# Rounding constant off by ScalarE, fp4 sizes ahead of rounding, normalise ahead of sums: one change in five stages of an eight-layer kernel

## The chip, the cores and the metric

The kernel runs as one program on one core of a Trainium2 chip. The metric is its device time in microseconds: 2191.97, the median of 3 runs (2181.08 to 2193.73). The engines are PE (TensorE), DVE (VectorE), ACT (ScalarE), POOL (GpSimd) and SP, which issues DMAs. PEld is TensorE's loading of weights.

## The reference, cut to what matters

Eight layers, each added to x of 16 batches x 256 tokens x 256 numbers, each behind a layer norm without weights. Three kinds matter here.

```python
def act_quant(x):                      # one-bit stage, L0 ffn
    scale = 127.0 / jnp.clip(jnp.max(jnp.abs(x), axis=-1, keepdims=True), 1e-05)
    return jnp.clip(jnp.round(x * scale), -128, 127) / scale
...
h = bit_linear(x, w1)                  # 256 -> 1024, weights rounded to -1, 0, 1
h = depthwise_conv1d(h.transpose(0, 2, 1), conv_w, conv_b)
h = jax.nn.silu(h.transpose(0, 2, 1))
return bit_linear(h, w2)               # 1024 -> 256, h through act_quant again
...
scores = jnp.einsum('bhqd,bhkd->bhqk', qh, kh) * scale   # attention: 16 heads, 77 keys
attn = jax.nn.softmax(scores, axis=-1)                   # L1, L2 (masked) and L3
...
def fp4_quant_dequant(x):              # fp4 stage, L2 ffn: blocks of 16 numbers
    scale = jnp.maximum(jnp.max(jnp.abs(xb), axis=-1, keepdims=True) / 6.0, 1e-12)
    idx = jnp.searchsorted(_MID, jnp.abs(xb / scale))    # to 0, .5, 1, 1.5, 2, 3, 4, 6
    return _GRID[idx] * jnp.sign(xb) * scale
gate, y = fp4_linear(x, w_gate), fp4_linear(x, w_up)     # 256 -> 704, both sides quantised
return fp4_linear(jax.nn.silu(gate) * y, w_down)
```

## The kernel before

x stays in SBUF as 32 tiles of 128 tokens (`x_resid`), two tiles (TB = 2) to a batch b. The eight layers run one after the other, each as a block of five engine programs that are tied by counting semaphores. Within a layer every engine walks over the batches in a fixed order written out by hand in a function `step(b, p)`; p is the parity for double buffers. `batches` calls it: the first two batches and the last ones are unrolled, the middle is a loop over pairs. One step works on several batches at once (b + 2 is normalised while b + 1 is multiplied and b - 1 leaves), so the order of calls inside `step` is the order in which an engine meets its waits. Nothing on an engine overtakes.

**One-bit stage (`bit_ffn`, 224 to 504 us).** Rounding is done by adding the constant MAGIC = 1.5 x 2^23 and taking it off again. ACT turns hidden activations of a batch from PSUM with scale and MAGIC into `hm` (`round_h`, L728, 128x1024, float32), POOL takes MAGIC off and writes `hq` in bf16 (`magic_off`, L781), TensorE turns it (`back`), ACT copies that to `hqt` (`keep_back`, L735) and TensorE multiplies by w2 (`out`). `hm` and `hq` exist once per tile t. DVE does the convolution (`conv`, two passes, L663 and L667), the row maxima of h (`amax_h`), the quantisation of the next batch's x (`quantise_x`: L629, L631, L633, L634 on the sizes, L643 and L647 on the numbers) and the low part of x (`xt_low`, L653), for which ACT writes the high part (L757). ACT also does bias and centre tap (`centre`, L717), SiLU (L722) and the normalisation (`act_xn`, L849).

**Attention (`attention`, L1 504 to 770, L2 1040 to 1369, L3 1690 to 1975 us).** A batch has 4 units n of 128 queries x 8 heads x 77 keys. TensorE scores; DVE takes the maxima (L1180) and the difference (L1186, not for unit 1); ACT takes the exponential (L1299, for unit 1 with bias and sum, L1306); `sums` on DVE adds up (L1192) and inverts (L1197); `scale` on POOL multiplies (L1427, L1429); TensorE turns the result (L1028) and attends. `norm.dve_xn` (L858, two instructions of 128x256) normalises batch b + 2 once POOL has the root (L836), and TensorE turns it (L866) ahead of attending. In L2 each batch first gets four rows gathered by POOL's DMA and added by DVE (`combine`, L1215).

**Fp4 stage (`fp4_ffn`, 1369 to 1690 us).** Six pieces of weights, each batch's x and each batch's two units of h pass through the same steps, `Fp4Item`: `amax` (DVE, L2335), `scale` (DVE, L2339), `recip` (DVE, L2343), `divide` (POOL, L2347), `size` (ACT, L2351), `magic` (DVE, L2355), `round` (DVE, L2359, reads two SBUF tensors), `finish` (POOL: take off, L2364, and multiply, L2367). DVE works in slots: `slot(new, old)` does the head of one item and the tail of the item before it. For h the slot begins with gate x up (L2573). TensorE then turns xq (`turn`, L2485) and hq (`turn_h`, L2505), multiplies x by the gate and up weights (`gate_up`, three products each for high and low parts) and h by the down weights (`down`, L2513). `w_high` and `w_low` split the turned weights, `x_high` and `xt_low` (L2562) x.

## Time and profile before

| | us |
|---|---|
| runs (3) | 2181.08, 2191.97, 2193.73 |
| the profiled execution | 2192.13 |
| its span, first to last instruction | 2190.4 |
| mean granted TensorE clock | 0.924 of full |
| busy over the span: PE, DVE, ACT, POOL | 1786.7, 1663.3, 1139.3, 974.9 |

The profile takes one execution. Busy time by stage shows which engine is full where; the groups by line show the mean length of one instruction; the timeline shows instructions in order, neighbours of one line merged, with the idle time before them and what ended it. An instruction that waits for something other than a semaphore shows no idle time: it starts and lasts longer.

### The profile page before, as it was taken

Reading aid. Unit: us, or ns where it says so; the run is one execution under the profiler, and the core shown is the slowest. Engines: PE = TensorE matmul, PEld = TensorE weight load, DVE = VectorE, ACT = ScalarE, POOL = GpSimd, SP = SyncE. Lnnn points to the kernel's source line nnn. Section 1 sums busy time; section 2 is a strip of 40 time slices with the busy share of each in tenths; the row PEclk is TensorE's granted clock in tenths of the full one; section 3 lists DMA queues with packets and bytes.
Section 4 is the critical chain, followed back from the end, with each engine's and each line's share of the span. In section 5 each row is a group of like instructions: output and inputs, shape, how many; then the busy total and the mean of one; then the engine's idle time right before and its main releaser. Section 6 shows DMA issues by size and latency. Waiting matters only on the chain. (4 is left out here: it accounts for less than half of the span.)

```text
span 2190.4 us, 41537 instructions
## 1 busy us (share of the span) xinstructions
PE 1786.7 (82%) x12330; PEld 1484.3 (68%) x12330; DVE 1663.3 (76%) x3870; ACT 1139.3 (52%) x2912; POOL 974.9 (45%) x1161
## 2 busy tenths in 40 slices
PE   6997567677888889898678777388888788888999
PEld 4776456665666579897455555278777566668998
DVE  3555899976999778554788886677776699977776
ACT  2332577764666644465355555233333466655555
POOL 0000233224566457200667774677776365642221
PEclk7999698878999979999799999589999899999999
DMA  6001970002000012355100000000000100000000
GB/s 183 1 0 32 386 249 0 0 0 73 1 0 0 0 68 71 114 179 167 33 27 26 28 26 10 20 1 0 0 0 0 39 1 0 0 0 11 24 19 24
DMA packets 90091, 99.40 MB, mean 45 GB/s; under 512 B 6193, under 2 KB 85125, under 8 KB 89989
## 3 DMA queue, kind: packets, MB, share of 16 engines
q1 hardware_dynamic: 83845, 81.38, 11.4%
q0 software_dynamic: 6144, 16.79, 2.4%
q8 instruction: 49, 0.80, 0.2%
q14 instruction: 53, 0.43, 0.1%
HBM read 39.95 MB, written 58.20 MB: 45 GB/s over the span
## 5 line engine op out<-in xcount | busy, mean ns | idle before, releaser
L1427 POOL TENSOR_TENSOR L_prob<-L_raw,L_inv 128x512 f32<-128x512 f32 x192 | 205.9, 1073 | 232.3 <-DVE L_inv L1197 231.7
L1329 ACT ACTIVATE L_pt<-ps 128x512 f32<-128x512 f32 x192 | 114.8, 598 | 149.3 <-PE ps L1028 145.1
L1180 DVE TENSOR_REDUCE L_neg_max<-ps 128x8 f32<-128x616 f32 x192 | 152.3, 793 | 43.3 <-PE ps L1012 42.9
L2288 ACT ACTIVATE L3f_act<-ps,expert_b 128x256 f32<-128x256 f32 x256 | 107.5, 471 | 84.0 <-PE ps L84 84.0
L84 PE MATMUL ps<-L3f_xt_hi,L3f_w_hi 128*128 128x256 f32 x512 | 149.1, 291 | 0.0
L1306 ACT ACTIVATE L_raw<-ps,L_neg_max 128x77 f32<-128x77 f32 x384 | 118.7, 336 | 56.7 <-DVE L_neg_max L1180 56.4
L84 PE MATMUL ps<-L3f_xt_lo,L3f_w_hi 128*128 128x256 f32 x512 | 145.1, 283 | 0.0
L84 PE MATMUL ps<-L3f_xt_hi,L3f_w_lo 128*128 128x256 f32 x512 | 145.0, 283 | 0.0
L1028 PE MATMUL ps<-ident,L_prob 128*128 128x128 f32 x768 | 129.4, 292 | 2.5 <-ACT L_pt L1332 2.5
L1438 POOL DMA_INDIRECT w_ffn<-slots,slot_at x64 | 63.8, 997 | 143.6 <-POOLq L135 132.8
L781 POOL TENSOR_TENSOR L0f_hq<-L0f_h_magic,L0f_magic 128x1024 bf16<-128x1024 f32 x32 | 60.6, 1893 | 146.8 <-ACT L0f_h_magic L728 146.8
L1186 DVE TENSOR_TENSOR L_raw<-ps,L_neg_max 128x616 f32<-128x616 f32 x144 | 115.1, 799 | 7.3
L1047 PE MATMUL ps<-w_att,L_rep 128*104 128x256 f32 (+1 forms) x384 | 101.3, 409 | 21.3 <-ACT L_pt L1329 21.3
L1299 ACT ACTIVATE L_raw<-L_raw 128x616 f32<-128x616 f32 x144 | 102.8, 714 | 26.9 <-DVE L_raw L1186 26.9
L1192 DVE TENSOR_REDUCE L_total<-L_raw 128x8 f32<-128x616 f32 x144 | 112.8, 784 | 0.5 <-ACT L_raw L1299 0.5
L2225 DVE SCALAR_TENSOR_TENSOR L3f_acc<-L3f_act,L3f_gates,L3f_acc 128x512 f32<-128x512 f32 x112 | 84.1, 751 | 35.7 <-ACT L3f_act L2288 33.4
L1028 PEld LDWEIGHTS ps<-ident,L_prob 128*128 128x128 f32 x768 | 83.0, 144 | 39.4 <-issue 36.0
L84 PE MATMUL ps<-L2f_w_gu_hi,L2f_xt_hi 128*128 128x352 f32 x256 | 90.0, 352 | 18.2 <-DVE L2f_xt_lo L2562 14.2
L1012 PE MATMUL ps<-L_k_diag_hi,L_qt_hi 64*128 64x308 f32 x384 | 81.7, 421 | 27.2 <-DVE L_qt_lo L1152 23.5
L1047 PEld LDWEIGHTS ps<-w_att,L_rep 128*104 128x104 f32 (+1 forms) x384 | 68.7, 189 | 45.2 <-ACT L_pt L1329 25.8
L1012 PEld LDWEIGHTS ps<-L_k_diag_hi,L_qt_hi 64*128 64x128 f32 x384 | 37.4, 191 | 90.6 <-issue 72.5
L84 PEld LDWEIGHTS ps<-L3f_xt_lo,L3f_w_hi 128*128 128x128 f32 x512 | 98.7, 193 | 0.0
(396 smaller groups left out, 6521.5 us busy)
## 6 DMA issues: line engine op xcount, KB each, us to landing
slots<-zero_rows SPq DMA_DIRECT2D x6, 5760.0 KB, 36.0
w_ffn<-slots SPq DMA_DIRECT2D x39, 256.0 KB, 2.7
slots<-w_ffn SPq DMA_DIRECT2D x39, 256.0 KB, 2.2
out_x<-x_resid SPq DMA_DIRECT2D x16, 256.0 KB, 2.1
x_resid<-in_x SPq DMA_DIRECT2D x1, 3072.0 KB, 21.9
w_ffn<-in_w_t SPq DMA_DIRECT2D x2, 1024.0 KB, 6.8
w_ffn<-in_expert_w SPq DMA_DIRECT2D x2, 1024.0 KB, 6.6
ctx_t<-in_ctx_t SPq DMA_DIRECT2D x1, 1232.0 KB, 5.6
```

Source lines behind the costliest of these rows:

```text
L84: last = pe.matmul(out, lhs[a], rhs[b], start=start and i == 0, stop=stop and i == 2)
L1012: last = pe.matmul(c.ps[:, bank, 0:QUAD], qt[a][rows, p, m, t * P:(t + 1) * P], k_diag[b_][rows, p, m, :, :], start=not masked and i == 0, ...
L1028: last = pe.transpose(c.ps[:, PT_BANK + n % 2, i * P:(i + 1) * P], prob[:, n, i * P:(i + 1) * P], c.ident[:, :])
L1047: last = pe.matmul(c.ps[0:rows, PT_BANK + 1, part * D:(part + 1) * D], st[:, p, k, :], wv[:, k, :], start=k == 0, stop=k == KC - 1)
L1180: v.tensor_reduce(nm, sc, X_AXIS, ALU.max, negate=True).then_inc(maxed, 1)
L1186: v.tensor_tensor(raw[:, n, :].rearrange("p (q h s) -> p q h s", q=2, s=S2), sc, nm.unsqueeze(3).broadcast_to([P, 2, HC // 2, S2]), ALU.ad ...
L1192: v.tensor_reduce(total[:, p, n, :], raw[:, n, :].rearrange("p (h s) -> p h s", s=S2), X_AXIS, ALU.add).then_inc(summed, 1)
L1299: a.activation(raw[:, n, :], raw[:, n, :], ACT.Exp).then_inc(exped, 1)
L1306: last = a.activation(raw[:, n, h * S2:(h + 1) * S2], c.ps[:, bank, col:col + S2], ACT.Exp, bias=neg_max[:, p, n, h:h + 1], accum_out=tota ...
L1329: a.activation(pt[:, m, :, t * P:(t + 1) * P], c.ps[:, PT_BANK + n % 2, :].rearrange("p (i s) -> p i s", i=NP), ACT.Copy).then_inc(pt_done, 1)
L1427: g_.tensor_tensor(prob[:, n, 0:HC * C64].rearrange("p (h s) -> p h s", s=C64), src[:, :, 0:C64], by.broadcast_to([P, HC, C64]), ALU.mult)
L2288: a.activation(act[:, e % 4, o, :], c.ps[:, O_BANK + e % 4, o * S:(o + 1) * S], ACT.Gelu, bias=c.expert_b[:, e, o:o + 1]).then_inc(act_don ...
```

## The change

In `bit_ffn` the subtraction of MAGIC goes from POOL to ACT, as an ACTIVATE with a bias of -MAGIC from a second column of `magic`; `magic_off(e, 0)` stands at k == 2 ahead of the normalisation, `magic_off(e, 1)` ahead of `keep_back(e, 0)`. In `attention` DVE normalises batch b + 2 ahead of `sums(f, q, 0)`, where f = b + 1. In `fp4_ffn` a slot takes the new item's maximum, then the old one's magic, the new one's scale and reciprocal, and the old one's rounding last; x is quantised two batches ahead in place of one (its statistics three), the last weight piece is finished in step 0, TensorE turns x(b + 1) right behind its first `gate_up`, and the orders of ACT and POOL follow. `batches` gets `ahead`, which unrolls four batches at the end in place of two.

```diff
-def batches(eng, step, lead, tail=0):
-
-
-    last = B - 2
+def batches(eng, step, lead, tail=0, ahead=2):
+
+
+    last = B - ahead - ahead % 2
...
+
+            def magic_off(b, t):
+                a.wait_ge(rounded, upto(b, TB, t + 1))
+                if second(b, 1):
+                    a.wait_ge(back_banked, upto(b - 1, TB, t + 1))
+                a.activation(hq[:, t, :], hm[:, t, :], ACT.Identity, bias=magic[:, 1:2]).then_inc(hq_done, 1)
 
...
+                    if k == 2 and exists(e):
+                        magic_off(e, 0)
                     if k == 2 and exists(b + 2):
                         norm.act_xn(a, b + 2, p, lambda a: a.wait_ge(norm.turned, upto(b, 1)))
...
+                    magic_off(e, 1)
                     keep_back(e, 0)
...
-            def magic_off(b, t):
-                g.wait_ge(rounded, upto(b, TB, t + 1))
-                if second(b, 1):
-                    g.wait_ge(back_banked, upto(b - 1, TB, t + 1))
-                g.tensor_tensor(hq[:, t, :], hm[:, t, :], magic[:, :].broadcast_to([P, HID]), ALU.subtract).then_inc(hq_done, 1)
-
             def step(b, p):
                 if exists(b + 2):
                     norm.pool_rstd(g, b + 2, p)
-                if exists(b - 1):
-                    magic_off(b - 1, 0)
-                    magic_off(b - 1, 1)
...
                     v.tensor_tensor(rows, rows, c.ps[:, O_BANK, :].rearrange("p (t d) -> p t d", t=TB), ALU.add).then_inc(x_done, 1)
-                if exists(f):
-                    sums(f, q, 0)
                 if exists(g):
                     norm.dve_xn(v, g, p, lambda v: v.wait_ge(norm.turned, upto(b, 1)))
                 if exists(f):
+                    sums(f, q, 0)
                     max_shift(f, q, 2)
                     keep_tail(f, q)
                     sums(f, q, 1)
...
             def step(b, p):
                 e = b - 1
+                if exists(b):
+                    gate_up(b, p, 0)
+                if exists(b + 1):
+                    turn(b + 1, 1 - p)
                 if isinstance(b, int) and b == 1:
                     pe.wait_ge(w_dn_done, DN_LOADS)
-                if exists(b):
-                    gate_up(b, p, 0)
-                if isinstance(b, int) and b == 0:
-                    for i in range(GU_LOADS, GU_LOADS + DN_LOADS):
-                        turn_w(i)
                 if exists(e):
                     turn_h(e, 0)
                 if exists(b - 2):
                     down(b - 2, 1)
                 if exists(b):
                     gate_up(b, p, 1)
+                if isinstance(b, int) and b == 0:
+                    for i in range(GU_LOADS, GU_LOADS + DN_LOADS):
+                        turn_w(i)
                 if exists(e):
                     turn_h(e, 1)
-                if exists(b + 1):
-                    turn(b + 1, 1 - p)
-                if exists(e):
                     down(e, 0)
 
...
                         v.wait_ge(up_banked, upto(new.b, U, u + 1))
                         v.tensor_tensor(halves(h[:, u, :]), halves(sil[:, u, :]), c.ps[:, GU_BANK + 2:GU_BANK + 4, 0:HALF],
                                         ALU.mult).then_inc(h_done, 1)
-                    elif new.per == len(PIECES):
-                        if new.j >= 2:
-                            v.wait_ge(w_scaled, new.j - 1)
-                    else:
+                        v.wait_ge(h_done, upto(new.b, U, u + 1))
+                    elif new.per == 1:
                         v.wait_ge(norm.xn_done, upto(new.b, TB))
-                        if second(new.b, 1):
-                            v.wait_ge(xq_done, upto(new.b - 1, 1))
+                    new.amax(v)
                 if old is not None:
                     old.magic(v)
                 if new is not None:
                     if new.per == U:
-                        v.wait_ge(h_done, upto(new.b, U, new.j + 1))
-                    new.amax(v)
+                        before(v, hq_done, new.b, U, new.j, U)
+                    elif new.per == 1:
+                        if second(new.b, 1):
+                            v.wait_ge(xq_done, upto(new.b - 1, 1))
+                    elif new.j >= 2:
+                        v.wait_ge(w_scaled, new.j - 1)
+                    new.scale(v)
+                    new.recip(v)
                 if old is not None:
                     old.round(v)
-                if new is not None:
-                    if new.per == U:
-                        before(v, hq_done, new.b, U, new.j, U)
-                    new.scale(v)
-                    new.recip(v)
...
+            def unit(b, u):
+                return h_item(b, u) if exists(b) else None
+
+            w = [w_item(i) for i in range(len(PIECES))]
+
             def step(b, p):
-                e, f, g = b - 1, b + 1, b + 2
-
-                def unit(b, u):
-                    return h_item(b, u) if exists(b) else None
-                x_new = x_item(f, 1 - p) if exists(f) else None
-                slot(x_new, unit(e, 1))
+                e, f = b - 1, b + 2
+                x_new = x_item(f, p) if exists(f) else None
+                slot(x_new, w[5] if isinstance(b, int) and b == 0 else unit(e, 1))
                 slot(unit(b, 0), x_new)
-                if exists(g):
-                    norm.dve_stats(v, g, p)
+                if exists(b + 3):
+                    norm.dve_stats(v, b + 3, 1 - p)
+                if exists(b + 1):
+                    xt_low(b + 1, 1 - p)
                 if exists(b - 2):
                     add_y(b - 2)
...
-                if exists(f):
-                    xt_low(f, 1 - p)
...
-            slot(x0, w[1])
+            slot(x[0], w[1])
             norm.dve_stats(v, 1, 1)
-            slot(w[2], x0)
+            slot(w[2], x[0])
             w_low(0)
             w_low(1)
             slot(w[3], w[2])
             w_low(2)
             w_low(3)
-            slot(None, w[3])
+            norm.dve_stats(v, 2, 0)
+            slot(x[1], w[3])
             xt_low(0, 0)
-            for i in range(4, GU_LOADS):
-                w_low(i)
-            slot(w[4], None)
+            w_low(4)
+            w_low(5)
+            slot(w[4], x[1])
+            w_low(6)
+            w_low(7)
             slot(w[5], w[4])
-            slot(None, w[5])
-            batches(v, step, 0, 2)
+            batches(v, step, 0, 2, ahead=3)
 
         @block.scalar
...
-                e, f = b - 1, b + 1
+                e, f = b - 1, b + 2
+                if isinstance(b, int) and b == 0:
+                    w_item(5).size(a)
                 if exists(e):
                     h_item(e, 1).size(a)
                 if exists(b):
                     silu(b, 0)
+                if exists(f):
+                    x_item(f, p).size(a)
+                if exists(b + 1):
+                    x_high(b + 1, 1 - p)
+                if exists(e):
+                    keep_h(e, 0)
+                if exists(b):
+                    silu(b, 1)
+                    h_item(b, 0).size(a)
                 if isinstance(b, int) and b == 0:
                     for i in range(GU_LOADS, GU_LOADS + DN_LOADS):
                         w_high(i)
-                if exists(f):
-                    x_item(f, 1 - p).size(a)
-                if exists(e):
-                    keep_h(e, 0)
-                if exists(b):
-                    h_item(b, 0).size(a)
-                if exists(b):
-                    silu(b, 1)
-                if exists(b + 2):
-                    xn(b + 2, p)
+                if exists(b + 3):
+                    xn(b + 3, 1 - p)
                 if exists(e):
                     keep_h(e, 1)
-                if exists(f):
-                    x_high(f, 1 - p)
...
+                e, f = b - 1, b + 2
                 if exists(f):
-                    x_item(f, 1 - p).divide(g)
+                    x_item(f, p).divide(g)
+                if isinstance(b, int) and b == 0:
+                    finish_w(5)
                 if exists(e):
                     finish_h(e, 1)
                 if exists(b):
                     h_item(b, 0).divide(g)
                 if exists(f):
-                    finish_x(f, 1 - p)
-                if exists(b + 2):
-                    norm.pool_rstd(g, b + 2, p)
+                    finish_x(f, p)
+                if exists(b + 3):
+                    norm.pool_rstd(g, b + 3, 1 - p)
                 if exists(b):
                     h_item(b, 1).divide(g)
                     finish_h(b, 0)
```

## Rows read from the trace of the kernel before

**Rows 1.** Busy time of each engine by stage (windows): start:end, us, PE, PEld, DVE, ACT, POOL, PEclk.
```profile
224.00:504.00 280.00, 187.37 (x1344) 166.22 (x1344) 248.15 (x641) 195.79 (x369) 77.91 (x80) 0.83 0.33 118
504.00:770.00 266.00, 228.13 (x1664) 165.22 (x1664) 230.21 (x464) 168.30 (x523) 148.38 (x208) 0.97 0.06 15
1040.00:1369.00 329.00, 255.40 (x1769) 176.52 (x1767) 262.05 (x520) 163.42 (x516) 214.17 (x268) 0.92 0.09 26
1369.00:1690.00 321.00, 248.85 (x1396) 227.90 (x1396) 238.25 (x422) 115.03 (x175) 226.22 (x206) 0.90 0.01 4
1690.00:1975.00 285.00, 240.03 (x1712) 175.03 (x1712) 235.61 (x473) 172.19 (x528) 154.71 (x214) 0.96 0.03 8
```

**Rows 2.** Bit stage, 224 to 504 us, DVE groups (view by lines): busy us, mean ns, idle before.
```profile
L631 DVE TENSOR_SCALAR L0f_x_amax<-L0f_x_amax 128x2 f32<-128x2 f32 x16 | 22.3, 1394 | 0.6
...
L631 DVE TENSOR_SCALAR L0f_h_amax<-L0f_h_amax 128x1 f32<-128x1 f32 x32 | 4.9, 154 | 1.1
```

**Rows 3.** Bit stage, one batch, all engines (timeline): start us, us, engine, line, tiles, idle before.
```profile
365.38 1.89 POOL L781 TENSOR_TENSOR L0f_hq<-L0f_h_magic,L0f_magic 128x1024 bf16<-128x1024 f32 x1 [1.86 <-ACT L0f_h_magic L728]
...
365.96 1.34 DVE L631 TENSOR_SCALAR L0f_x_amax<-L0f_x_amax 128x2 f32<-128x2 f32 x1
...
369.71 0.60 ACT L757 ACTIVATE L0f_xt_hi<-ps 128x512 fp32r<-128x512 f32 x1 [1.10 <-PE ps L866]
...
370.43 0.69 DVE L653 TENSOR_TENSOR L0f_xt_lo<-ps,L0f_xt_hi 128x512 fp32r<-128x512 f32 x1
```

**Rows 4.** Fp4 stage, ACT groups (view by lines), the nearest forms to the new instruction.
```profile
L2351 ACT ACTIVATE L2f_h_m<-L2f_h_t 128x704 bf16<-128x704 f32 x31 | 24.5, 791 | 75.8 <-POOL L2f_h_t L2347 75.8
...
L2351 ACT ACTIVATE L2f_x_m<-L2f_x_t 128x512 bf16<-128x512 f32 x16 | 10.1, 630 | 29.6 <-POOL L2f_x_t L2347 29.6
```

**Rows 5.** Attention L1, tile L_ln_xn, DVE (view by tile): ns min/median/max, start; who waited.
```profile
L858 DVE TENSOR_SCALAR L_ln_xn<-x_resid,L_ln_mean_var,L_ln_rstd x32: 361/414/1143, 507.3 to 735.4; 128x256 f32 x24, 128x256 f32<-128x256 f32 x8
...
  PE ps L866: 9.8, 13
```

**Rows 6.** Attention L1, one batch, all engines (timeline).
```profile
642.91 0.69 POOL L836 TENSOR_TENSOR L_ln_rstd<-L_ln_var_eps,neg_half 128x2 f32<-128x2 f32 x1
...
643.37 0.68 DVE L1236 TENSOR_TENSOR x_resid<-x_resid,ps 128x512 f32 x1
...
644.96 1.47 DVE L858 TENSOR_SCALAR L_ln_xn<-x_resid,L_ln_mean_var,L_ln_rstd 128x256 f32 x2
...
645.15 1.12 POOL L1427 TENSOR_TENSOR L_prob<-L_raw,L_inv 128x512 f32<-128x512 f32 x1 [1.55 <-DVE L_inv L1197]
```

**Rows 7.** Attention L2, 1100 to 1330 us, PE on tile L_ln_xn (view by tile): idle until.
```profile
  DVE L_ln_xn L858: 29.2, 12
```

**Rows 8.** Attention L2, one batch, all engines (timeline).
```profile
1191.24 2.53 DVE L1215 SCALAR_TENSOR_TENSOR x_resid<-w_ffn,coef,x_resid 128x256 f32<-128x256 f32 x4
...
1191.40 1.18 POOL L1427 TENSOR_TENSOR L_prob<-L_raw,L_inv 128x512 f32<-128x512 f32 x1 [1.36 <-DVE L_inv L1197]
...
1197.50 1.12 POOL L1427 TENSOR_TENSOR L_prob<-L_raw,L_inv 128x512 f32<-128x512 f32 x1 [1.51 <-DVE L_inv L1197]
```

**Rows 9.** Fp4 stage, one batch, all engines (timeline).
```profile
1505.17 1.39 POOL L2367 TENSOR_TENSOR L2f_hq<-L2f_h_t,L2f_h_sc 128x704 f32<-128x704 f32 x1 [0.16 <-POOL L2f_h_t L2364]
...
1505.73 1.58 DVE L2359 SCALAR_TENSOR_TENSOR L2f_h_t<-L2f_h_t,L2f_h_m 128x704 f32<-128x704 f32 x1
...
1508.88 1.52 POOL L2364 TENSOR_TENSOR L2f_h_t<-L2f_h_t,L2f_h_m 128x704 f32<-128x704 f32 x1
...
1515.66 1.06 POOL L2367 TENSOR_TENSOR L2f_xq<-L2f_x_t,L2f_x_sc 128x512 f32<-128x512 f32 x1
...
1522.92 1.50 DVE L2359 SCALAR_TENSOR_TENSOR L2f_h_t<-L2f_h_t,L2f_h_m 128x704 f32<-128x704 f32 x1
```

**Rows 10.** Fp4 stage, POOL at its start (timeline).
```profile
1392.46 1.65 POOL L2367 TENSOR_TENSOR L2f_xq<-L2f_x_t,L2f_x_sc 128x512 f32<-128x512 f32 x1
...
1433.43 1.38 POOL L2347 TENSOR_TENSOR L2f_h_t<-L2f_h,L2f_h_rs 128x704 f32<-128x704 f32 x1 [1.43 <-DVE L2f_h_rs L2343]
```

More of the change, by code:

```diff
@@ L604, in _ @@
             v.memset(ones[:, :], 1.0).then_inc(w_steps, 1)
-            v.memset(magic[:, :], MAGIC).then_inc(w_steps, 1)
+            v.memset(magic[:, 0:1], MAGIC).then_inc(w_steps, 1)
+            v.memset(magic[:, 1:2], -MAGIC).then_inc(w_steps, 1)
             v.wait_ge(*c.loaded[name])
@@ L2702, in _ @@
             w_high(3)
+            xn(1, 1)
             w_item(3).size(a)
             x_high(0, 0)
-            xn(1, 1)
-            for i in range(4, GU_LOADS):
-                w_high(i)
+            w_high(4)
+            w_high(5)
+            xn(2, 0)
+            x_item(1, 1).size(a)
+            w_high(6)
+            w_high(7)
             w_item(4).size(a)
-            w_item(5).size(a)
-            batches(a, step, 0, 2)
+            batches(a, step, 0, 2, ahead=3)
         @block.gpsimd
```

26 lines of the change are left out of this document (13 added, 13 removed).

## The prediction

> **What bounds the kernel now.** I read the busy time by stage first [rows 1]. The change touches five stages: the one-bit stage, the three attentions and the fp4 stage. VectorE (DVE) is the busiest engine in the one-bit stage (248 of 280 us), and in L1 level with TensorE (230 against 228 of 266); in L2's attention and in fp4 nobody is above 0.80. So a removed DVE microsecond counts in the first two kinds, and in the others the question is which chain of waits closes a batch.
>
> Then the groups by line and single batches in order of time, looking for an instruction whose length changes. There is one pattern. In the one-bit stage line 631 on 128x2 numbers takes 1.39 us on average; on 128x1 numbers it takes 0.15 [rows 2]. The batch shows why: POOL's subtraction runs from 365.38 to 367.27, and line 631 starts at 365.96 and ends at 367.30 [rows 3]. The reciprocals and sums do not stretch. In attention the second half of `dve_xn` (line 858) takes 1.14 us in place of 0.41 [rows 5], while POOL's `scale` runs from 645.15 [rows 6]. In fp4 line 2359 (two SBUF inputs) starts at 1505.73 and takes 1.58 us, because POOL's multiplication holds until 1506.56 [rows 9]. It works the other way too: POOL's 128x512 multiplication takes 1.65 us once, 1.06 normally, when line 2359 was already running [rows 9, 10]. So the two engines hold each other back on some SBUF instructions, and whoever comes second waits. The Trainium skill (GPSIMD Engine Reference, Specifications) says it too: their SBUF interfaces are shared, and contended by DVE instructions "with two SBUF inputs" or in a two-port mode. The trace agrees with it, and by that rule the moved rounding of fp4, which has two SBUF inputs, speaks against this change (below).
>
> **One-bit stage: the subtraction goes from POOL to ACT.** Two 1.89 us POOL instructions a batch go, and with them DVE's loss on line 631: 1.39 - 0.15 = 1.24 us a batch [rows 2]. Two ACT instructions come. ACT has none from SBUF on 1024 columns; the nearest are 128x704 in 0.79 and 128x512 in 0.63 us [rows 4], so 0.84 ns a column, 1.06 us at 1024. With a pointer bias I take 1.05 us from start to start (bounds 0.9 and 1.2). The Trainium skill (ScalarE: Activation LUTs, What ACT_TABLE_LOAD costs) has 280 + 0.833 N ns with a pointer bias and 93 ns overlap, an estimate of 1.04 us from its page; the sum would be the same. ACT is busy 196 of 280 us, so 16 x 2 x 1.05 = 34 us fit as a total, but not where they are put. `magic_off(e, 0)` comes directly ahead of the normalisation and of `xt_hi`, for which DVE's `xt_low` waits. Before, ACT idled 1.10 us in front of `xt_hi`, because DVE was late by its stall [rows 3]. The stall goes (-1.2 on DVE), the idle time goes too, and 1.05 us of work fills it: `xt_lo` starts at about 370.3 in place of 370.43. I take 0.15 us a batch, 2 us in all (bounds: gain 0.4 a batch or 6 us; loss 4 us, if ACT takes 1.2 each). The second subtraction stands behind the last SiLU, ahead of `keep_back`; the next thing ACT does after that is to wait for TensorE's next pair of hidden blocks (part of ACT's 84 idle us, 280 - 196), and that wait hides it, at 1.05 us a batch if the cover went. The extra memset costs 0.06 us once.
>
> **Attention: normalise ahead of sums.** After the residual add (ends 644.05) DVE first did sums(f, 0), which released POOL's scale at 645.15, which then held line 858. In the new order 858 comes first: rstd is done at 643.60 [rows 6], before the add is, so there is no new wait, and POOL is idle. 858 costs 2 x 0.41 less overlap, 0.73 us shorter a batch. Behind it sums(f, 0) and POOL's scale start 0.75 later; TensorE needs that unit only in the next step. How much of 0.73 arrives? TensorE waited for 858 9.8 us in 13 places: 0.75 a batch at most [rows 5]. Once that wait is gone it is on its own loop (scores, turn, attend, queries, then `q_low`). I take 0.45 us a batch, between the bounds, 15 batches, 6.5 us in L1 and the same in L3, whose rows repeat it (bounds 0 and 0.73 a batch: 0 to 11 each).
>
> L2 differs: TensorE waits 29.2 / 12 = 2.4 us a batch for 858 [rows 7], and the normalisation comes 1.6 earlier (0.73 and the sums ahead of it). But a batch there is closed by POOL and DVE: scale 3 at 1191.40 beside four combine instructions of two SBUF inputs (2.53 us), then statistics, rstd, sums, scale 0 at 1197.50 [rows 8]. The normalisation now lies in that chain (+0.75), and combine can start some 1.2 earlier, where it meets more of POOL's work. Net -0.45 in this batch; I take 0.33, 5 us in all (bounds: +0.75 a batch, 11 us slower, if combine gains nothing; -1.6, 24 us faster, if all arrives).
>
> **Fp4: sizes ahead of rounding, tokens further ahead.** A batch takes 1522.92 - 1505.73 = 17.2 us [rows 9]. TensorE is busy 249 us in the stage [rows 1], 15.5 a batch with the weights' share, so I put its floor at 15.0; in every batch it waits for xq and for `xt_lo`. Both waits go, since x is a step further ahead. Then POOL and DVE close the batch. Followed from POOL's division of unit 1 (start 0), with POOL instructions of 1.38, 1.52 and 1.39 us for a unit and about 1.06 to 1.17 for x [rows 9, 10]: division, then subtraction and multiplication of unit 0, end 4.4. DVE's magic slips in between them, but its scale meets the multiplication and waits to 4.4; reciprocal 4.8. Now the round (1.58 less the 0.83 that it was held, about 0.8; two SBUF inputs) stands directly behind the reciprocal and is running when POOL wants to divide x: POOL starts at 5.6, and with unit 1's two instructions ends at 9.6. Scale, reciprocal, round of x: 10.7; division of unit 0: 12.1. DVE: variance, `xt_low`, add, h, maximum, magic, scale, reciprocal, round, 4.7 together: next start at 16.8. So 0.4 us a batch, 5 us in 13 to 15 batches (bounds: 2.2, where TensorE's 15.0 closes it; -2.0, where three rounds at 0.7, 0.5 and 0.7 are added to the chain and nothing is saved). At the start POOL's first division of a batch's second unit was at 1433.43 [rows 10], 64 us into the stage. There the slots are a chain: POOL's division, ACT's size, then on DVE magic, the next maximum (about 0.9), the round (0.8), scale, reciprocal, next division. The maximum now runs while DVE waits for ACT, and the round comes after the reciprocal. About 0.9 us a slot over eight slots, and token batch 1 fills POOL's idle time: I come to 1424.7, 9 us earlier (bounds 0 and 14).
>
> **Sum.** 2 + 6.5 + 5 + 6.5 + 14 = 34 us. The profiled execution took 2192.13 us, of which the span is 2190.4; it is within 0.2 of the median of the runs, 2191.97. So 2192 - 34 = 2158 us.
>
> **Rivals.** *A, as above*, 2158, own range 2140 to 2172: chance 0.48.
> *B, the shared access frees more*: fp4 falls to TensorE's 15.0 us (2.2 x 15 = 33, with 9 at the start 42) and attention keeps most of 0.73: 2192 - 2 - 9 - 5 - 42 - 9 = 2125. For it: DVE and POOL each have 80 to 95 us free in fp4 [rows 1]. Against it: they wait in turn. 0.14.
> *C, the time is given back*: the attentions stay on TensorE's loop, ACT closes the one-bit batch, fp4 has only its start: 2192 - 12 = 2180. For it: in the one-bit stage ACT's new microsecond lands exactly in the gap. 0.26.
> *D, slower, by one mechanism*: the round behind the reciprocal keeps POOL from dividing, three times a batch, 2.0 us. For it: the 1.65 us row. Against it: before, the round stood in front of the reciprocal at full length, 1.50 and 1.58 us in the two batches shown [rows 9]. Priced alone: fp4 +2.0 x 16 = 32, start gains nothing, the other stages -20: 2204. It decides from 1.3 us a batch (20 / 15). 0.12. By the skill's rule named above this is the expected outcome of that move; my chain has the hold in it and still comes out shorter.
>
> **Numbers.** About 1% is what a measurement of this kernel tells from no change: 2170 and 2214 are the borders. A is nearly all faster, B faster, C within, D mostly within: faster 0.60, same 0.33, slower 0.07. The range takes in A and B's price and C, and leaves out D and the ends: 2124 to 2188.
>
> **What would show it.** Line 631 on 128x2 at 0.17 us or less, new ACT instructions at 1.1 to 1.2 us, no idle time ahead of `xt_hi`, a batch 0.15 shorter; line 858 at 0.41 in both halves and batches of 14.7 in L1 and L3 (now (735.4 - 507.3) / 15 = 15.2 [rows 5]), 0.3 shorter in L2; in fp4 POOL's divisions stretched by 0.5 to 0.7, no TensorE wait for `xt_lo`, 16.8 a batch. A fp4 batch over 17.2, or attention batches unchanged at 15.2, make it wrong.

## The result: 2119.7 us, a gain twice the forecast

| | before | after |
|---|---|---|
| median of the runs | 2189.35 us (2181.08 to 2193.73, 4 runs) | 2119.69 us (2117.83 to 2122.66, 4 runs) |
| profiled execution | 2192.13 us | 2122.66 us |
| its span, mean granted clock | 2190.4 us, 0.924 | 2120.9 us, 0.938 |

The ratio is 0.9687, 95% interval [0.9654, 0.9721]: 68.5 us off 2189.35. The forecast was 34 us, and 2119.7 is 4 us below the lower end of its range. The direction was right; the sizes were too small, above all in fp4.

Busy time by stage, in the view by windows of the changed kernel (start and end, length, then PE, PEld, DVE, ACT, POOL, clock). The stretches are the one-bit stage, L1's attention and fp4; [rows 1] has them of before.

```profile
211.00:495.00 284.00, 173.52 (x1346) 156.13 (x1346) 239.77 (x653) 226.42 (x401) 17.33 (x48) 0.87 0.37 129
495.00:753.00 258.00, 225.16 (x1664) 165.90 (x1664) 220.52 (x465) 166.03 (x523) 146.01 (x208) 0.96 0.06 16
1347.00:1652.00 305.00, 255.66 (x1455) 235.55 (x1456) 252.08 (x433) 118.39 (x181) 259.17 (x211) 0.93 0.02 5
```

The one-bit stage has POOL nearly empty (17 us in place of 78) and ACT at 226 in place of 196. In fp4 TensorE is now busy 256 of 305 us, in the windows of before 249 of 321. Lengths from the first to the last instruction that names a tile of the stage, before and after: one-bit 292.1 and 284.2, fp4 336.1 and 300.0. The three attentions, each from the end of the feed-forward stage before it to the start of the next: L1 266.7 and 257.8, L2 339.8 and 335.5, L3 267.6 and 256.4. Such a length differs between executions of one kernel: a second profile of the changed kernel has 260.7, 336.9 and 256.3.

**One-bit.** Line 631 of before is 632 now; the views of that line and of one batch:

```profile
L632 DVE TENSOR_SCALAR L0f_h_amax<-L0f_h_amax x32: 153/154/155, 250.6 to 486.2; 128x1 f32<-128x1 f32 x32
L632 DVE TENSOR_SCALAR L0f_x_amax<-L0f_x_amax x16: 168/169/171, 228.4 to 455.1; 128x2 f32<-128x2 f32 x16
```

```profile
363.46 1.16 ACT L736 ACTIVATE L0f_hq<-L0f_h_magic,L0f_magic 128x1024 bf16<-128x1024 f32 x1
...
364.50 1.10 ACT L850 ACTIVATE L0f_ln_xn<-x_resid,L0f_ln_shift,L0f_ln_rstd 128x256 f32 x2
...
365.49 0.60 ACT L766 ACTIVATE L0f_xt_hi<-ps 128x512 fp32r<-128x512 f32 x1
...
366.20 0.69 DVE L654 TENSOR_TENSOR L0f_xt_lo<-ps,L0f_xt_hi 128x512 fp32r<-128x512 f32 x1 [1.25 <-ACT L0f_xt_hi L766]
```

Line 632 on 128x2 takes 0.17 us, never more, where [rows 2] has 1.39 on average. The new ACT instruction takes 1.16, the normalisation and `xt_hi` come behind it, and VectorE now stands idle 1.25 us until ACT's `xt_hi`: the wait has changed sides, from ACT waiting for VectorE [rows 3]. ACT's next instruction starts 1.04 us behind the new one, as the 1.05 of the forecast had it.

**Attention.** Line 858 of before is 859 now. By source, all 96 of the three attentions, in ns:

```profile
L859 DVE TENSOR_SCALAR L_ln_xn<-x_resid,L_ln_mean_var,L_ln_rstd x96: 398/406/415, 498.7 to 1869.0; 128x256 f32<-128x256 f32 x48, 128x256 f32 x48
```

None is above 0.42 us; [rows 5] has up to 1.14. A batch, from one `xt_lo` of attention to the next, ten in the middle of each stage: L1 15.03 before, 14.36 after; L2 19.24 and 18.95; L3 15.02 and 14.34.

**Fp4.** One batch in order of time, POOL and DVE alone, from POOL's division of unit 1 to the next one, and the first rows of the batch behind it. It answers to [rows 9].

```profile
1447.37 1.91 POOL L2347 TENSOR_TENSOR L2f_h_t<-L2f_h,L2f_h_rs 128x704 f32<-128x704 f32 x1 [0.31 <-DVE L2f_h_rs L2343]
...
1449.24 1.53 POOL L2364 TENSOR_TENSOR L2f_h_t<-L2f_h_t,L2f_h_m 128x704 f32<-128x704 f32 x1
...
1450.85 1.39 POOL L2367 TENSOR_TENSOR L2f_hq<-L2f_h_t,L2f_h_sc 128x704 f32<-128x704 f32 x1
1450.90 1.38 DVE L2339 TENSOR_SCALAR L2f_x_sc<-L2f_x_am 128x32 f32<-128x32 f32 x1
...
1452.58 0.83 DVE L2359 SCALAR_TENSOR_TENSOR L2f_h_t<-L2f_h_t,L2f_h_m 128x704 f32<-128x704 f32 x1
1452.74 1.57 POOL L2347 TENSOR_TENSOR L2f_x_t<-L2f_ln_xn,L2f_x_rs 128x512 f32<-128x512 f32 x1 [0.50 <-DVE L2f_x_rs L2343]
...
1455.87 0.17 DVE L2339 TENSOR_SCALAR L2f_h_sc<-L2f_h_am 128x44 f32<-128x44 f32 x1
...
1455.98 1.39 POOL L2367 TENSOR_TENSOR L2f_hq<-L2f_h_t,L2f_h_sc 128x704 f32<-128x704 f32 x1 [0.18 <-POOL L2f_h_t L2364]
...
1456.42 1.49 DVE L2359 SCALAR_TENSOR_TENSOR L2f_x_t<-L2f_x_t,L2f_x_m 128x512 f32<-128x512 f32 x1
...
1457.33 1.84 POOL L2347 TENSOR_TENSOR L2f_h_t<-L2f_h,L2f_h_rs 128x704 f32<-128x704 f32 x1
...
1457.84 0.74 DVE L824 BATCH_NORM_STATS2 L2f_ln_stats<-x_resid 128x6 f32 x2
...
1463.02 1.91 POOL L2347 TENSOR_TENSOR L2f_h_t<-L2f_h,L2f_h_rs 128x704 f32<-128x704 f32 x1 [0.31 <-DVE L2f_h_rs L2343]
...
1466.55 0.17 DVE L2339 TENSOR_SCALAR L2f_x_sc<-L2f_x_am 128x32 f32<-128x32 f32 x1
...
1467.02 1.70 DVE L2359 SCALAR_TENSOR_TENSOR L2f_h_t<-L2f_h_t,L2f_h_m 128x704 f32<-128x704 f32 x1
...
1467.93 1.71 POOL L2347 TENSOR_TENSOR L2f_x_t<-L2f_ln_xn,L2f_x_rs 128x512 f32<-128x512 f32 x1
```

This batch takes 1463.02 - 1447.37 = 15.65 us, the next 15.20, and so on in turn: 15.43 on average, against 17.2 before and 16.8 in the forecast. TensorE no longer waits for x: in six batches of before it waited 7.1 us for `xt_lo` and 5.5 us for xq, in six of after for neither. POOL's divisions are stretched, as expected, by the round that runs when they want to start: 1.91 in place of 1.39 for a unit, 1.57 in place of 1.06 for x. Two rows matter for what follows: the scale of x (1450.90) meets POOL's multiplication and takes 1.38 us; the scale of unit 0 (1455.87) begins 0.11 us ahead of the multiplication (1455.98) and takes 0.17. In the next batch both scales take 0.17. A scale that slips in does not take the hold away, it passes it on: the round behind it (1456.42, 1467.02) takes 1.49 and 1.70 us where a free one takes 0.63 and 0.83. But the reciprocal is out in time, and POOL's division starts as soon as its multiplication ends (1467.93), not 0.50 us behind it (1452.74).

The second token batch's gate_up starts 50.6 us after the first fp4 instruction, before 64.7: the start of the stage gives 14.1 us. From there to the last down, 271.4 us are 249.4: 22 us for 14 to 15 batches. The forecast had another mark for the start, POOL's first division of a batch's second unit, at 1433.43 before [rows 10]. It is now here:

```profile
1401.67 1.39 POOL L2347 TENSOR_TENSOR L2f_h_t<-L2f_h,L2f_h_rs 128x704 f32<-128x704 f32 x1
```

The stage begins at 1369.66 before and 1347.63 after, so this division comes 63.8 and 54.0 us into it: 9.7 us earlier. By that mark the same 36 us divide into 9.7 at the start and 26.1 in the fifteen batches from there (255.8 and 229.7 us). The two marks differ because x is now quantised a batch further ahead, and gate_up follows it.

### The profile page after: what moved, and what is told of

It is laid out like the page before. It is cut to its first block and busy times, and to the rows that moved or that the text cites. A ratio compares the mean times of both kernels' runs of the same rounds, so it can differ in the third digit from the quotient of the medians.

```text
span 2120.9 us, 41454 instructions
## 1 busy us (share of the span) xinstructions
PE 1752.9 (83%) x12330; PEld 1465.3 (69%) x12330; DVE 1618.8 (76%) x3871; ACT 1162.0 (55%) x2944; POOL 931.8 (44%) x1129
## 5 line engine op out<-in xcount | busy, mean ns | idle before, releaser
L1438 POOL DMA_INDIRECT w_ffn<-slots,slot_at x64 | 63.8, 997 | 143.6 <-POOLq L135 132.9
L1048 PE MATMUL ps<-w_att,L_rep 128*104 128x256 f32 (+1 forms) x384 | 96.8, 395 | 22.0 <-ACT L_pt L1329 22.0
L837 POOL TENSOR_TENSOR L0f_ln_rstd<-L0f_ln_var_eps,neg_half 128x2 f32<-128x2 f32 x16 | 11.1, 696 | 231.9 <-DVE L0f_ln_var_eps L831 231.9
L84 PEld LDWEIGHTS ps<-L3f_xt_hi,L3f_w_hi 128*128 128x128 f32 x512 | 98.6, 193 | 0.0
L84 PEld LDWEIGHTS ps<-L3f_xt_hi,L3f_w_lo 128*128 128x128 f32 x512 | 98.5, 192 | 0.0
```

The costliest lines, as they stand in the source:

```text
L84: last = pe.matmul(out, lhs[a], rhs[b], start=start and i == 0, stop=stop and i == 2)
L1048: last = pe.matmul(c.ps[0:rows, PT_BANK + 1, part * D:(part + 1) * D], st[:, p, k, :], wv[:, k, :], start=k == 0, stop=k == KC - 1)
```

## The experiments

Differences are the ratio to the kernel before, run in turn with it on the same chip, times its median there (2186.9, 2186.6, 2186.3 and 2185.8 in the four groups). The changed kernel, run again in the third group, stands at 0.9695 [0.9680, 0.9710], 66.7 us.

### One part at a time

The one-bit part alone. The edit, in short (with the memset and the counts that go with it):

```diff
 (scalar)
+                    if k == 2 and exists(e):
+                        magic_off(e, 0)
...
                 if exists(e):
+                    magic_off(e, 1)
                     keep_back(e, 0)
 (gpsimd)
-                if exists(b - 1):
-                    magic_off(b - 1, 0)
-                    magic_off(b - 1, 1)
```

> The kernel before with the one-bit part alone. If the stage's 7.9 us (from the first TensorE-side start of the stage to its end, after against before) belong to this part and the parts don't act on each other: 7 to 9 us faster than before, about 2181, 15.5 us a batch. If part of it came from elsewhere (the clock, or what the stage ahead leaves behind): the 2 us of the forecast, about 2187.

Measured: 2181.18 us, ratio 0.9977 [0.9966, 0.9988], 5.0 us faster (2.6 to 7.4): above my 2 us and below the 7.9 that the two traces differ by. The other profiles show that such a pair is not enough. The stage's length, first to last instruction, is 292.1 us in the first profile of before, but 288.9, 287.5 and 287.7 in the three kernels of this group that leave the one-bit stage as it was. With the part in it: 284.2 (after), 285.3 here, and 281.9 to 285.3 in the six later kernels that have it unchanged; the mean of these eight is 284.0, that of the four without it 289.0 (288.0 without the first profile). So the part brings 4 to 5 us by the stage and 5.0 by the runs, and about 3 us of the 7.9 belong to the one execution. The granted clock alone does not explain them. Here is the end of the stage in the view by windows, of the kernel before, of the one with fp4 alone changed, and of the one with the slot order alone (below):

```profile
450.00:495.00 45.00, 31.92 (x223) 27.84 (x222) 32.78 (x79) 28.15 (x52) 11.36 (x6) 0.77 0.00 1
```

```profile
450.00:495.00 45.00, 28.05 (x222) 24.55 (x223) 29.50 (x73) 28.07 (x49) 12.96 (x7) 0.87 0.00 1
```

```profile
450.00:495.00 45.00, 30.05 (x222) 25.98 (x223) 28.89 (x72) 27.46 (x47) 12.37 (x7) 0.79 0.00 1
```

The clock was 0.77, 0.87 and 0.79 with the same code, and the stage 292.1, 287.5 and 287.7 us: the third has nearly the low clock of the first and the length of the second. What stretched the first profile stays open.

The attention part alone:

```diff
-                if exists(f):
-                    sums(f, q, 0)
                 if exists(g):
                     norm.dve_xn(v, g, p, ...)
                 if exists(f):
+                    sums(f, q, 0)
                     max_shift(f, q, 2)
```

> The kernel before with the attention part alone (normalisation ahead of the first sums, in L1, L2 and L3). Parts independent: 8.9 + 4.3 + 11.2 = 24 us faster, about 2165, with batches of 14.4 in L1 and L3. If TensorE's own loop closes these batches, as forecast: 18 us faster or less, about 2171, batches of 14.6.

Measured: 2165.61 us, ratio 0.9895 [0.9876, 0.9914], 23.0 us faster. L1's batches 14.37 us, L2's 19.00, L3's 14.35 (before 15.03, 19.24, 15.02). So the first theory holds: the parts are independent, and more arrives than TensorE's own loop should have let through.

The fp4 part alone (all of it: slot order, token batches two ahead, the lists of the other engines):

```diff
-                x_new = x_item(f, 1 - p) if exists(f) else None    # f = b + 1
+                x_new = x_item(f, p) if exists(f) else None        # f = b + 2
...
-            batches(v, step, 0, 2)
+            batches(v, step, 0, 2, ahead=3)
```

> The kernel before with the whole fp4 part alone. Parts independent: 36 us faster, about 2153, of it 14 at the start of the stage and 1.6 in each of 13 batches. If L2's attention hands fp4 a different start, or L3 takes something back: 25 to 32 us.

Measured: 2151.85 us, ratio 0.9836 [0.9817, 0.9854], 35.9 us faster; the stage takes 301.3 us. The three parts alone add to 63.9 us, the whole is 66.7 and 68.5 in two measurements: they add, within what was measured. The question is fp4: 36 us where I had 14.

### Fp4: the slot order and the tokens further ahead

The slot order alone, on the kernel before. The edit, without the waits, which move along with the maximum and the scale:

```diff
+                    new.amax(v)
                 if old is not None:
                     old.magic(v)
                 if new is not None:
...
-                    new.amax(v)
-                if old is not None:
-                    old.round(v)
-                if new is not None:
...
                     new.scale(v)
                     new.recip(v)
+                if old is not None:
+                    old.round(v)
```

> The kernel before with only the new order inside a slot of fp4 (maximum, magic, scale, reciprocal, round); token batches stay one ahead and the lists of the other engines stay. Theory 1, the chain of POOL and DVE closes the batch and the order inside the slot shortens it: 15 to 24 us faster, 16.0 to 16.4 a batch. Theory 2, TensorE's waits for xq and xt_lo (5.5 and 7.1 us in six batches of before, 2.1 a batch) close it, and only x further ahead takes them away: 0 to 6 us faster, still 17 a batch, most of that at the start of the stage.

Measured: 2171.89 us, ratio 0.9927 [0.9912, 0.9943], 16.0 us faster, with 4.2 us of it at the start (gate_up of batch 1 after 60.5 us in place of 64.7) and batches of 16.04 and 16.72 in turn, 16.4 on average. Theory 1. By the forecast's mark the start gives 5.1 us and the fifteen batches 10.4.

The other half: the changed kernel with the slot order put back (the same edit the other way).

> The changed kernel with the order inside a fp4 slot put back (magic, maximum, round, scale, reciprocal), token batches still two ahead, the other lists as changed. Theory 1, the two halves of the fp4 part add (the slot order alone gave 0.8 a batch and 4 us at the start, 16 us): this one loses 16 us of the 67 that the changed kernel gains, 2135, batches of 16.2. Theory 2, each half alone removes the same wait: it stays within 5 us of the changed kernel, about 2120.

Measured: 2149.18 us, ratio 0.9835 [0.9819, 0.9850]: 36.1 us faster than before and 31 slower than the changed kernel. Both theories miss. The batches take 17.01 and 17.11 us, so that tokens further ahead alone take only 0.14 us off a batch, but 9.6 us off the start (55.1 us in place of 64.7). Slot order alone 0.8 a batch, tokens alone 0.14, together 1.8: they need each other. By the forecast's mark it is 5.2 us in the fifteen batches beside the 10.4 of the slot order, and 26.1 together. At the start they simply add, 4.2 + 9.6 = 13.8 of 14.1, or 5.1 + 4.7 = 9.8 of 9.7 by the forecast's mark. "Tokens alone" is here all of the fp4 part but the slot order, the lists of the other engines too.

Why the old order stays at 17, in one batch of this kernel in order of time:

```profile
1476.28 1.39 POOL L2367 TENSOR_TENSOR L2f_hq<-L2f_h_t,L2f_h_sc 128x704 f32<-128x704 f32 x1 [0.16 <-POOL L2f_h_t L2364]
...
1476.84 1.57 DVE L2359 SCALAR_TENSOR_TENSOR L2f_h_t<-L2f_h_t,L2f_h_m 128x704 f32<-128x704 f32 x1
...
1478.33 0.17 DVE L2339 TENSOR_SCALAR L2f_x_sc<-L2f_x_am 128x32 f32<-128x32 f32 x1
...
1478.97 1.06 POOL L2347 TENSOR_TENSOR L2f_x_t<-L2f_ln_xn,L2f_x_rs 128x512 f32<-128x512 f32 x1 [1.30 <-DVE L2f_x_rs L2343]
```

The round of the old unit (line 2359, 1476.84) runs into POOL's multiplication (1476.28 to 1477.67) and takes 1.57 us; scale and reciprocal stand behind it, and POOL, done at 1477.67, waits for them 1.3 us. In the changed order the scale pays that wait (1450.90, 1.38 us), the reciprocal follows, and the round takes 0.83 while POOL starts its division beside it; or the scale slips in front, and then the round pays, with the reciprocal already out.

### Does the place of the round matter, or that the sizes are early?

The changed kernel with scale and reciprocal ahead of the magic too, so the round is no longer directly behind the reciprocal:

```diff
                     new.scale(v)
                     new.recip(v)
                 if old is not None:
+                    old.magic(v)
                     old.round(v)
```

> The changed kernel with scale and reciprocal of the new unit ahead of the old unit's magic too (maximum, scale, reciprocal, magic, round). Theory 1: the divisions are released without waiting for ScalarE's size, the POOL chain gets shorter and TensorE's 15.0 us closes the batch in place of 15.43: 3 to 7 us faster than the changed kernel, about 2115. Theory 2: the magic and round come later by what scale waits for POOL (up to 1.4 us a slot), POOL's subtraction waits for them, and the batch gets longer: 5 to 15 us slower, about 2130.

Measured: 2152.98 us, ratio 0.9845 [0.9828, 0.9861]: 33 us slower than the changed kernel. Theory 2, at over twice its price. Batches of 17.15 and 17.68. One of them:

```profile
1474.34 1.39 POOL L2347 TENSOR_TENSOR L2f_h_t<-L2f_h,L2f_h_rs 128x704 f32<-128x704 f32 x1 [1.28 <-DVE L2f_h_rs L2343]
...
1474.49 1.99 DVE L2359 SCALAR_TENSOR_TENSOR L2f_h_t<-L2f_h_t,L2f_h_m 128x704 f32<-128x704 f32 x1
...
1478.25 1.39 POOL L2367 TENSOR_TENSOR L2f_hq<-L2f_h_t,L2f_h_sc 128x704 f32<-128x704 f32 x1 [0.16 <-POOL L2f_h_t L2364]
...
1478.43 1.41 DVE L2355 TENSOR_SCALAR L2f_h_m<-L2f_h_m 128x704 bf16<-128x704 bf16 x1
...
1479.59 1.16 POOL L2347 TENSOR_TENSOR L2f_x_t<-L2f_ln_xn,L2f_x_rs 128x512 f32<-128x512 f32 x1
...
1479.87 1.63 DVE L2359 SCALAR_TENSOR_TENSOR L2f_h_t<-L2f_h_t,L2f_h_m 128x704 f32<-128x704 f32 x1
...
1485.15 1.39 POOL L2347 TENSOR_TENSOR L2f_h_t<-L2f_h,L2f_h_rs 128x704 f32<-128x704 f32 x1 [0.58 <-DVE L2f_h_rs L2343]
...
1485.25 1.84 DVE L2359 SCALAR_TENSOR_TENSOR L2f_x_t<-L2f_x_t,L2f_x_m 128x512 f32<-128x512 f32 x1
```

Here POOL's divisions come first and keep their length (1.39, 1.16, 1.39), and the three rounds that start 0.1 to 0.3 us behind them take 1.99, 1.63 and 1.84 us; the magic at 1478.43 waits too. In the changed kernel, behind a scale that has waited, the round starts 0.16 us ahead of the division (1452.58, 1452.74), keeps its 0.83, and POOL loses 0.52. So the same pair of instructions costs VectorE 0.8 to 1.2 us or POOL 0.3 to 0.5, by which of them starts first. The Trainium skill (SBUF — State Buffer, Who interferes with whom) says that issue order, not op shape, decides who blocks. The traces agree. The 33 us are those of the whole edit, though: it also puts magic behind the scale and its wait for POOL, and no run parts the two.

### What the slipped scales are worth

A memset of 128x128 ahead of the scale of unit 0:

```diff
                         before(v, hq_done, new.b, U, new.j, U)
+                        if new.j == 0:
+                            v.memset(late[:, :], 0.0)
...
                     new.scale(v)
```

> The changed kernel with one memset of 128x128 on VectorE (an estimate of 0.2 us) directly ahead of the scale of unit 0 in every fp4 batch. Theory 1: in the changed kernel that scale slips into the 0.17 us gap between POOL's subtraction and its multiplication, which my forecast had not seen; 0.2 us later it meets the multiplication, waits for its end (1.39 us) and unit 0 is divided about 0.9 us later: batches of 16.0 to 16.4 and 9 to 15 us slower than the changed kernel, about 2131. Theory 2, the gap carries nothing and TensorE or POOL as a whole closes the batch: 0 to 3 us slower, about 2121.

Measured: 2124.25 us, ratio 0.9725 [0.9707, 0.9743], 6.6 to 8 us slower than the changed kernel of the other groups (0.9695 and 0.9687), between the two theories. The memset took 0.17 us and pushed the scale behind the multiplication in every second batch only. So the steady batches of this trace and of the changed kernel are a table: both scales slip (the changed kernel) 15.20; one waits 15.65 to 15.71; both wait, once, 16.05. One row stands against a plain rule by recorded starts: in the other batches this scale starts at 1453.29, 0.03 us behind POOL's multiplication (1453.26, 1.39 us), takes 0.12 and is not held. How close two starts may be is not shown.

So the last run put a memset of 128x256 ahead of both scales:

```diff
                     elif new.per == 1:
...
+                        v.memset(late[:, :], 0.0)
```

> The changed kernel with a memset of 128x256 (0.27 us) ahead of the scale of x and ahead of that of unit 0 in every fp4 batch, so that both meet POOL's multiplication. In e6_gap a batch takes 15.2 us where both slip in ahead of it (the changed kernel's own), 15.65 to 15.71 where one waits and 16.05 in the one batch where both wait. Theory 1, the two waits that my forecast had in every batch are what the changed kernel saves by luck of 0.1 us: all batches 16.05 to 16.2, 8 to 10 us slower than the changed kernel, about 2128; and what is left to my 16.8 (0.6 to 0.75) is not the waits but how I added the chain. Theory 2, both waits cost their full length (1.2 us each): batches of 16.8 as forecast, 18 us slower, 2138.

Measured: 2130.18 us, ratio 0.9747 [0.9733, 0.9761], 11 to 13 us slower than the changed kernel; the steady batches take 16.13 to 16.15 us. Theory 1 by the batch; the total is a little above it. One batch:

```profile
1480.23 1.91 POOL L2347 TENSOR_TENSOR L2f_h_t<-L2f_h,L2f_h_rs 128x704 f32<-128x704 f32 x1 [0.31 <-DVE L2f_h_rs L2343]
...
1483.72 1.39 POOL L2367 TENSOR_TENSOR L2f_hq<-L2f_h_t,L2f_h_sc 128x704 f32<-128x704 f32 x1
...
1484.03 1.11 DVE L2339 TENSOR_SCALAR L2f_x_sc<-L2f_x_am 128x32 f32<-128x32 f32 x1
...
1485.45 0.83 DVE L2359 SCALAR_TENSOR_TENSOR L2f_h_t<-L2f_h_t,L2f_h_m 128x704 f32<-128x704 f32 x1
1485.61 1.58 POOL L2347 TENSOR_TENSOR L2f_x_t<-L2f_ln_xn,L2f_x_rs 128x512 f32<-128x512 f32 x1 [0.51 <-DVE L2f_x_rs L2343]
...
1488.85 1.39 POOL L2367 TENSOR_TENSOR L2f_hq<-L2f_h_t,L2f_h_sc 128x704 f32<-128x704 f32 x1 [0.18 <-POOL L2f_h_t L2364]
...
1489.02 1.27 DVE L2339 TENSOR_SCALAR L2f_h_sc<-L2f_h_am 128x44 f32<-128x44 f32 x1
...
1490.66 0.63 DVE L2359 SCALAR_TENSOR_TENSOR L2f_x_t<-L2f_x_t,L2f_x_m 128x512 f32<-128x512 f32 x1
...
1490.83 1.71 POOL L2347 TENSOR_TENSOR L2f_h_t<-L2f_h,L2f_h_rs 128x704 f32<-128x704 f32 x1 [0.58 <-DVE L2f_h_rs L2343]
...
1491.21 0.74 DVE L824 BATCH_NORM_STATS2 L2f_ln_stats<-x_resid 128x6 f32 x2
...
1492.32 0.24 DVE L831 TENSOR_SCALAR L2f_ln_var_eps<-L2f_ln_mean_var 128x2 f32<-128x2 f32 x1
...
1496.22 0.83 DVE L2359 SCALAR_TENSOR_TENSOR L2f_h_t<-L2f_h_t,L2f_h_m 128x704 f32<-128x704 f32 x1
1496.38 1.91 POOL L2347 TENSOR_TENSOR L2f_h_t<-L2f_h,L2f_h_rs 128x704 f32<-128x704 f32 x1 [0.30 <-DVE L2f_h_rs L2343]
```

Both scales now wait (1.11 and 1.27), as my chain had them, and yet the batch is 16.15 and not 16.8. The memsets themselves hide in the waits: the first scale ends at 1485.14, 0.03 us behind POOL's multiplication, much as in the changed kernel (0.04). The rows show the rest. Counted from POOL's division of unit 1, the multiplication of unit 0 ends at 4.9 us (my chain: 4.4), that of unit 1 at 10.0 (9.6), the division of unit 0 at 12.3 (12.1), and the variance, the first item of VectorE's 4.7 us, starts at 12.1, just where the chain had it. So up to there the chain was 0.2 too short. Behind it stand 3.85 us in place of 4.7: POOL's next division (1496.38) starts 0.16 us behind the start of the round (1496.22) and pays with 0.52 of stretch, where the 4.7 had the round's full 0.8 ahead of it.

### What closes a one-bit batch

The changed kernel with the first subtraction behind `xt_hi`:

```diff
-                    if k == 2 and exists(e):
-                        magic_off(e, 0)
...
                         a.activation(xt[0][:, q, :, :], ...).then_inc(xt_hi_done, 1)
+                    if k == 2 and exists(e):
+                        magic_off(e, 0)
```

> The changed kernel with the first of ScalarE's two new subtractions of a one-bit batch put behind xt_hi, in place of ahead of the normalisation. Theory 1: VectorE's 1.25 us wait for xt_hi in each batch is all that the two moved subtractions left behind, and goes: 0.6 to 1.0 us a batch, 9 to 15 us faster than the changed kernel, about 2108. Theory 2, that time is late elsewhere (the hidden units reach TensorE 1.15 us later): within 3 us of the changed kernel.

Measured: 2111.07 us, ratio 0.9652 [0.9637, 0.9668], 76.1 us faster than before and 8 to 9 faster than the changed kernel (0.9687 and 0.9695). The stage takes 271.5 us in place of 284.2, and a batch 14.8. Theory 1, at or just below its low end by the runs. VectorE hardly stands idle ahead of `xt_lo` any more (2.4 us in ten batches, 9.8 in the changed kernel); in this batch not at all:

```profile
372.94 0.60 ACT L764 ACTIVATE L0f_xt_hi<-ps 128x512 fp32r<-128x512 f32 x1
...
373.44 1.14 ACT L736 ACTIVATE L0f_hq<-L0f_h_magic,L0f_magic 128x1024 bf16<-128x1024 f32 x1
...
373.57 0.69 DVE L654 TENSOR_TENSOR L0f_xt_lo<-ps,L0f_xt_hi 128x512 fp32r<-128x512 f32 x1
```

With the second subtraction given back to POOL as well (the edit against the changed kernel, without its waits, beside the one above):

```diff
 (scalar)
                 if exists(e):
-                    magic_off(e, 1)
                     keep_back(e, 0)
 (gpsimd)
+                if exists(b - 1):
+                    magic_off(b - 1, 1)
```

> The kernel of e8_order (first subtraction on ScalarE behind xt_hi), with the second subtraction of a one-bit batch back on POOL. Theory 1: only the first of POOL's two subtractions held line 632, which follows it; the second runs beside VectorE instructions that read PSUM and holds nobody, and ScalarE, busy 75 of 80 us in e8_order, gets 1.15 us a batch free: one-bit batches 0.2 to 0.5 us shorter than there, 3 to 8 us, about 2105. Theory 2: it holds an instruction of VectorE too, 1.2 us a batch come back: one-bit batches of 15.5 to 16, 10 to 18 us slower than e8_order, about 2125.

Measured: 2109.26 us, ratio 0.9649 [0.9634, 0.9664]; the stage takes 271.3 us, 0.2 less than without it, and the two kernels can't be told apart. The view by lines, 290 to 440 us, has the POOL instruction at its full length and line 632 short:

```profile
L792 POOL TENSOR_TENSOR L0f_hq<-L0f_h_magic,L0f_magic 128x1024 bf16<-128x1024 f32 x10 | 18.9, 1893 | 97.5 <-ACT L0f_h_magic L729 97.5
...
L632 DVE TENSOR_SCALAR L0f_x_amax<-L0f_x_amax 128x2 f32<-128x2 f32 x10 | 1.7, 169 | 0.3
```

So neither theory whole: POOL's second subtraction holds nobody, and ScalarE's 1.15 us a batch buy nothing once `xt_hi` is not behind them. VectorE, busy 76.4 of 80 us in both kernels, is then the likely one to close the batch; no run delays it to show that.

### What closes an attention batch

```diff
                     norm.dve_xn(v, g, p, ...)
+                    v.memset(late[:, :], 0.0)
```

> The changed kernel with one memset of 128x256 on VectorE (0.27 us, as line 1274 shows) behind the normalisation in each attention batch. Theory 1, VectorE's list closes the attention batch, and so 0.66 of the 0.73 us arrived: batches of L1 and L3 0.2 to 0.27 longer, the kernel 8 to 12 us slower than the changed one, about 2128. Theory 2, TensorE's own loop closes it, as my forecast had it: 0 to 0.1 a batch, 0 to 4 us slower, about 2120.

Measured: 2133.41 us, ratio 0.9752 [0.9733, 0.9772], 12.5 us slower than the changed kernel beside it (0.9695). L1's batches take 14.03 and 15.05 us in turn where the changed kernel's take 14.00 and 14.71, 0.19 more on average; L2's are 0.22 longer and L3's 0.09. By the batches that is 15 x 0.5 = 7.5 us, and the profiled execution is 6.5 us longer than that of the control. Theory 1 for L1 and L2; L3 is at the upper bound of theory 2. The other 5 us of the 12.5 stay open. The control:

> The changed kernel once more, as the one to compare this group with. On either theory 0.9687 of before within its interval, about 2118; its fp4 batches alternate between 15.2 and 15.65 again if that is the program's own pattern, and its one-bit batches differ by up to 0.25 us from those of the first profile if they follow the granted clock.

Measured: 2120.47 us, 0.9695 [0.9680, 0.9710]. Its fp4 batches alternate between 15.2 and 15.6 again; its one-bit batches take 15.88 us where the first profile had 15.71, at a granted clock of 0.85 from 290 to 370 us where that had 0.94; but the whole stage takes 284.4 us beside 284.2, so the clock did not set its length.

## Why the prediction was wrong, step by step

- **Which two hold each other, and that whoever comes second waits** [rows 9, 10]: right, and the runs show it both ways round.
- **One-bit, 2 us:** mechanism right (line 632 at 0.17, no idle time ahead of `xt_hi` on ACT, the new instruction at 1.15), size low: 5.0 measured (2.6 to 7.4), 4 to 5 by the lengths of the stage, and inside the bounds of +6 and -4. That ACT's new microsecond fills the gap ahead of `xt_hi` was right, and moving it gave 8 to 9 us more. The same reading says where the instruction should have gone.
- **Attention L1 and L3, 0.45 a batch:** the failed term is "it is on its own loop (scores, turn, attend, queries, then `q_low`)". 0.67 of 0.73 arrived in L1 and 0.68 in L3. `q_low` is a VectorE instruction, so this loop has VectorE's list in it; the filler of 0.27 us brought 0.19 a batch in L1 and 0.09 in L3, so VectorE's list closes the batch in part. With L2, 23.0 us where I had 18.
- **L2, 5 us:** 4.3 in the stage, 0.24 to 0.29 a batch against 0.33. The sum came out; its terms (+0.75 and -1.2) were not tested one by one.
- **Fp4, steady, 16.8 a batch:** this is the step that made the prediction wrong: 5 us forecast, 22 measured by the second gate_up, 26 by the forecast's own mark. Its path was right (with both scales held, VectorE's variance starts 12.1 us into the batch, as in the chain), and two of its terms were too large. First, "its scale meets the multiplication and waits": of the two scales on the chain, that of unit 0 never waits in the steady batches and that of x in every second, since a scale slips in around the 0.16 us between POOL's subtraction and multiplication. With both made to wait a batch takes 16.14, against 15.43 on average, so the slips are worth 0.71 a batch, some 9 to 10 us. The chain did not see that gap; that the order as written meets it is luck of 0.1 us, not design. Second, the last stretch, "4.7 together: next start at 16.8", which has the round's full 0.8 ahead of POOL's next division. It took 3.85, for POOL starts 0.16 us behind the round's start. Less the 0.2 that the chain was short before, this is the 0.66 between 16.8 and 16.14. The rest of the difference is at the end of the stage: the last three batches of the fifteen take 15.0 each, where before they took 17.2, 17.1 and 15.3; the forecast had no term for them.
- **Fp4, start, 9 us:** 9.7 by the forecast's own mark, but its two parts were off in opposite senses, which is luck. "About 0.9 us a slot over eight slots" is 7.2 where the slot order alone gave 5.1, and for the token batch further ahead 1.8 was left where it gave 4.7. The second gate_up, which the forecast did not price, comes 14.1 us earlier.
- **Rival B**, at 2125 and 0.14, was nearest. That shared access is freed and attention keeps most of 0.73 is what happened. Its fp4 price was TensorE's 15.0 as the floor: the 15.20 batch (1463.02 to 1478.22) has TensorE busy for 14.8 us, so that floor is close, but at 15.43 on average the chain of POOL and VectorE still closes the batch, since delays put into it lengthen it.
- **Rival D** had the place right and the sign wrong: the round directly behind the reciprocal does hold POOL, and that is the cheap way round. With POOL first, and magic later, the kernel is 33 us slower.

Against the forecast's terms the runs of the single parts give: fp4 22 (35.9 where I had 14), attention 5, one-bit 3, together 30 of the 34.5 us by the ratio; the parts alone add to 63.9 us against 66.7 and 68.5 for the whole, and what these last 3 to 5 us are is open.

## What to carry to other kernels

When two engines take turns at an access, write out both orders of each meeting and price them apart: the one that starts first keeps its length, and the loser pays most of the other's. Start such a chain with the engine that begins first, and charge the other only for its stretch. And a stage length read from one execution can be 3 to 4 us of 290 off from the next with the same code: take unchanged stages of other runs as the control before explaining a difference.

## What the runs showed that was not expected

- A VectorE instruction of 0.17 us decides over 0.45 us of a batch by whether it starts 0.1 us before or after POOL's multiplication; the kernel alternates between the two by itself, 15.20 and 15.65. A stable 15.20 was not tried; TensorE is busy for 14.8 us of such a batch, so not much lies below it.
- Freed time on VectorE and a transfer of work one batch further ahead gave 0.8 and 0.14 us a batch alone and 1.8 together, while at the start of the stage the same two simply added.
- The version with the first subtraction behind `xt_hi` beats both kernels: 2111.07 us, 0.9652 [0.9637, 0.9668] of the kernel before.
